# A GRU whose two batches go through each step together, with parts of the element work moved to GpSimd

### Which function is being tuned?

```python
def _L3_gnn_ref(x, in_mat, out_mat, ...):            # the GRU, T = 3 steps
    h = x
    for _ in range(T):
        a_in = jnp.einsum('nm,bmd->bnd', in_mat, h)
        a_out = jnp.einsum('nm,bmd->bnd', out_mat, h)
        av = jnp.concatenate([a_in, a_out], axis=-1)
        z = jax.nn.sigmoid(_lin(av, w3_w, w3_b) + _lin(h, u3_w, u3_b))
        r = jax.nn.sigmoid(_lin(av, w4_w, w4_b) + _lin(h, u3_w, u3_b))
        hv = jnp.tanh(_lin(av, w5_w, w5_b) + _lin(r * h, u5_w, u5_b))
        h = (1.0 - z) * h + z * hv
    return h
x = _layernorm(x + _L0_gnn_ref(x, L0_gnn_W, L0_gnn_a, L0_gnn_beta, adj))   # attention over adj
x = _layernorm(x + _L1_gnn_ref(x, adj, L1_gnn_Wq, L1_gnn_Wk, L1_gnn_Wv))   # masked relation, times v
x = _layernorm(x + _L2_gnn_ref(x, adj, L2_gnn_weight, L2_gnn_bias))        # norm_adj @ (x @ W) + bias
x = _layernorm(x + _L3_gnn_ref(x, adj, adj, ...))
```

### What was edited?

The GRU's tiles hold both graphs of a pair side by side. A weight product is made for 512 moving columns, one PSUM bank for each half i of the output features; the aggregation still multiplies 256 columns. The elementwise work goes by feature half i, both graphs in one instruction. The state update is written as (z-1)h, made ahead of the candidate, and (z+1) times candidate, with 0.5 folded into the weights. In layer 1 relation and value are one product with 512 moving columns. The low part of the whole new state (1,024 columns) goes from VectorE to GpSimd, and the u3 product waits for it only with its last four multiplications. Layer 2's scaled rows are written once by ScalarE, copied by ScalarE for the high part, and GpSimd makes their low part, where VectorE scaled and subtracted. GpSimd also takes over the negated mean and a scaling of layer 0. All orders are rewritten: a turn now holds the three GRU steps of pair g-2, the end of layer 1 and layer 2 of pair g-1, and layer 0 and the start of layer 1 of pair g.

```diff
+        def banks(name, columns=512):
+            return [ctx.enter_context(nc.psum_tensor(f"{name}{b}", [P, columns], F32)) for b in range(BG)]
+
+        pF, pA, pR = banks("front", 1024), banks("aggregate"), banks("gates")
...
+        XH = sb("XH", [P, BG * NT, D])
+        XR = sb("XR", [P, BG * NT, D])
+        YO = sb("YO", [P, BG * NT, D])
+        hN = split("hN", [P, DT, BG * NT, P])
+        hT = sb("hT", [P, DT, BG * N])
+        hTs = split("hTs", [P, DT, BG * N])
+        aT = split("aT", [P, DT, BG * N])
+        tr = sb("tr", [P, DT, BG * N])
+        tz = sb("tz", [P, DT, BG * N])
+        rh = sb("rh", [P, DT, BG * N])
+        rhs = split("rhs", [P, DT, BG * N])
+        keep = sb("keep", [P, DT, BG * N])
+        hv = sb("hv", [P, DT, BG * N])
...
+        halved = dict(u3=0.5, w4=0.5, w34=0.5, w5=0.5, u5=0.25)
...
+            def weighted(o, w, i, ks, right, start, stop):
+
+                return passes(o, [cut(w, k, i * P, i * P + P) for k in ks], [cut(right, k, 0, BG * N) for k in ks],
+                              start, stop)
...
+            def l1_rel_and_v(g, b):
+                s = f[b]
+                first(pe, g, c["matrix_lo"], made("w4"))
                 pe.wait_ge(s["part_hi"], parted(g, "yT"))
                 pe.wait_ge(s["part_lo"], parted(g, "yT"))
-                product(pF[b], xT[b], yT[b], N).then_inc(s["front_psum"], 1)
-
-            def l1_v(g, b):
-                s = f[b]
-                first(pe, g, c["matrix_lo"], made("wv"))
-                pe.wait_ge(s["rel_masked"], g + 1)
-                product(pF[b], xT[b], wv, D).then_inc(s["front_psum"], 1)
+                for i in range(NT):
+                    mm = passes(pF[b][:, i * 512:i * 512 + 512], [cut(xT[b], k, i * P, i * P + P) for k in range(DT)],
+                                [cut(yv[b], k, 0, N + D) for k in range(DT)], True, True)
+                mm.then_inc(s["front_psum"], 1)
...
-            def gate_u3(g, b, t):
-                s = f[b]
-                pe.wait_ge(s["hT_hi"], 3 * g + t + 1)
-                pe.wait_ge(s["hT_lo"], 3 * g + t + 1)
-                once(pe, s["z_ready"], 2 * (3 * g + t))
-                product(pR[b], u3, hTs[b], N, True, False)
...
-            def candidate_rh(g, b, t):
-                s = f[b]
-                pe.wait_ge(s["rh_hi"], 3 * g + t + 1)
-                pe.wait_ge(s["rh_lo"], 3 * g + t + 1)
-                product(pH[b], u5, rhs[b], N, False, True).then_inc(s["hv_psum"], 1)
-
-            def h_to_N(g, b, t):
-                s = f[b]
-                pe.wait_ge(s["h_new"], 3 * g + t + 1)
-                transpose_tiles(pA[b], hT[b]).then_inc(s["hN_psum"], 1)
...
+            def aggregate(g, t, i, adj):
+                pe.wait_ge(h[i]["hN_hi"], 3 * g + t + 1)
+                pe.wait_ge(h[i]["hN_lo"], 3 * g + t + 1)
+                pe.wait_ge(h[i]["hT_taken"], g + 1)
+                for b in range(BG):
+                    mm = passes(pA[i][:, b * N:b * N + N],
+                                [(hN[0][:, i, b * NT + k, :], hN[1][:, i, b * NT + k, :]) for k in range(NT)],
+                                [cut(adj, k, 0, N) for k in range(NT)], b == 0, True)
+                mm.then_inc(h[i]["a_psum"], 1)
+
+            def gate_u3_hi(g, t):
+
+                pe.wait_ge(l["hT_hi"], 3 * g + t + 1)
+                for i in range(DT):
+                    once(pe, h[i]["z_ready"], 3 * g + t)
+                    for k in range(DT):
+                        for w in range(2):
+                            pe.matmul(pR[i][:, :], u3[w][:, k, i * P:i * P + P], hTs[0][:, k, :],
+                                      start=k == 0 and w == 0, stop=False, skip_group_check=True)
+
+            def gate_u3_lo(g, t):
+                pe.wait_ge(l["hT_lo"], 3 * g + t + 1)
+                for i in range(DT):
+                    for k in range(DT):
+                        pe.matmul(pR[i][:, :], u3[0][:, k, i * P:i * P + P], hTs[1][:, k, :], start=False, stop=False,
+                                  skip_group_check=True)
+
+            def gate_r_both(g, t):
+                pe.wait_ge(h[0]["a_hi"], 3 * g + t + 1)
+                pe.wait_ge(h[0]["a_lo"], 3 * g + t + 1)
+                for i in range(DT):
+                    weighted(pR[i][:, :], w4, i, (0,), aT, False, False)
+
+            def gate_r(g, t, i):
+                pe.wait_ge(h[1]["a_hi"], 3 * g + t + 1)
+                pe.wait_ge(h[1]["a_lo"], 3 * g + t + 1)
+                weighted(pR[i][:, :], w4, i, (1,), aT, False, True).then_inc(h[i]["r_psum"], 1)
+
+            def candidate_a(g, t):
+                for i in range(DT):
+                    pe.wait_ge(h[i]["a_hi"], 3 * g + t + 1)
+                    pe.wait_ge(h[i]["a_lo"], 3 * g + t + 1)
+                for i in range(DT):
+                    weighted(pA[i][:, :], w5, i, (0, 1), aT, True, False)
+
+            def gate_z(g, t, i):
+                pe.wait_ge(h[i]["r_ready"], 3 * g + t + 1)
+                weighted(pR[i][:, :], w34, i, (0, 1), aT, False, True).then_inc(h[i]["z_psum"], 1)
+
+            def candidate_rh_both(g, t):
+                pe.wait_ge(h[0]["rh_hi"], 3 * g + t + 1)
+                pe.wait_ge(h[0]["rh_lo"], 3 * g + t + 1)
+                for i in range(DT):
+                    weighted(pA[i][:, :], u5, i, (0,), rhs, False, False)
+
+            def candidate_rh(g, t, i):
+                pe.wait_ge(h[1]["rh_hi"], 3 * g + t + 1)
+                pe.wait_ge(h[1]["rh_lo"], 3 * g + t + 1)
+                weighted(pA[i][:, :], u5, i, (1,), rhs, False, True).then_inc(h[i]["hv_psum"], 1)
+
+            def h_to_N(g, t, i):
+                pe.wait_ge(h[i]["h_new"], 3 * g + t + 1)
+                for q in range(BG * NT):
+                    mm = pe.transpose(pA[i][:, q * P:q * P + P], hT[:, i, q * P:q * P + P], ident[:, :])
+                mm.then_inc(h[i]["hN_psum"], 1)
...
+                    at(1, l1_turn_rel, 0)
+                    at(2, x3_to_T, 0)
+                    at(2, x3_to_T, 1)
+                    at(1, l1_out, 0)
+                    at(2, aggregate, 0, 0, adj)
+                    at(2, aggregate, 0, 1, adj)
+                    at(1, l1_turn_rel, 1)
+                    at(2, gate_u3_hi, 0)
+                    at(1, l1_out, 1)
+                    at(2, gate_u3_lo, 0)
+                    at(2, gate_r_both, 0)
+                    at(2, gate_r, 0, 0)
+                    at(2, gate_r, 0, 1)
+                    at(2, candidate_a, 0)
+                    at(2, gate_z, 0, 0)
+                    at(2, gate_z, 0, 1)
+                    at(1, l2_aggregate, 0, adj)
+                    at(2, candidate_rh_both, 0)
+                    at(2, candidate_rh, 0, 1)
+                    at(2, candidate_rh, 0, 0)
+                    at(1, l2_aggregate, 1, adj)
+                    at(1, l2_out, 0)
                     at(2, h_to_N, 0, 1)
+                    at(2, h_to_N, 0, 0)
+                    at(0, l0_s2_rows, 0)
...
+            def l2_x_scaled(g, b):
                 first(act, g, c["dinv_ready"], 1)
                 act.wait_ge(f[b]["x2_ready"], 2 * g + 2)
                 for k in range(NT):
-                    act.activation(hs[b][0][:, k, :], X2[b][:, k, :], ACT.Copy,
-                                   scale=dinv[:, k:k + 1]).then_inc(f[b]["part_hi"], 1)
+                    act.activation(XD[b][:, k, :], X2[b][:, k, :], ACT.Copy,
+                                   scale=dinv[:, k:k + 1]).then_inc(f[b]["xd_ready"], 1)
+
+            def l2_x_hi(g, b):
+                act.wait_ge(f[b]["xd_ready"], 2 * g + 2)
+                copy(flat(hs[b][0]), flat(XD[b])).then_inc(f[b]["part_hi"], 1)
 
...
+            def gate_r(g, t, i):
                 first(act, g, c["bias_ready"], 3)
-                act.wait_ge(s["r_psum"], 3 * g + t + 1)
+                act.wait_ge(h[i]["r_psum"], 3 * g + t + 1)
+                act.activation(tr[:, i, :], pR[i][:, :], ACT.Tanh, bias=br[:, i:i + 1],
...
+            def hT_hi(g, t):
                 for i in range(DT):
...
+                copy(flat(hTs[0]), flat(hT)).then_inc(l["hT_hi"], 1)
+
+            def hN_hi(g, t, i):
+                act.wait_ge(h[i]["hN_psum"], 3 * g + t + 1)
+                copy(hN[0][:, i, :, :].rearrange("p q c -> p (q c)"), pA[i][:, :]).then_inc(h[i]["hN_hi"], 1)
...
-            def l2_x_lo(g, b):
-                s = f[b]
-                dve.wait_ge(s["part_hi"], parted(g, "x2"))
-                for k in range(NT):
-                    dve.scalar_tensor_tensor(hs[b][1][:, k, :], X2[b][:, k, :], dinv[:, k:k + 1],
-                                             f32(hs[b][0][:, k, :]), ALU.mult, ALU.subtract).then_inc(s["part_lo"], 1)
...
-            def diff(g, b, t):
-                n = 3 * g + t
-
-                dve.wait_ge(f[b]["hv_ready"], 2 * n + 2)
-                dve.tensor_tensor(flat(rh[b]), flat(hv[b]), flat(hT[b]), ALU.subtract).then_inc(f[b]["diff_ready"], 1)
-
-            def gated(g, b, t):
```

(102 more changed lines are left out.)

1170 lines of the change are left out of this document (566 added, 604 removed).

### Where does the old version spend its time?

The page is one execution under the profiler, slowest core; times in us unless marked ns, Lnnn a source line. Parts: engine busy times, 40 slices in busy tenths (PEclk is TensorE's granted clock), DMA queues, the critical chain, the costliest instruction groups (busy, mean ns, idle before and its releaser), DMA issues.

```text
span 1322.4 us, 29203 instructions
## 1 busy us (share of the span) xinstructions
PE 1256.5 (95%) x10473; PEld 1236.5 (94%) x10473; DVE 1088.8 (82%) x2629; ACT 911.3 (69%) x2027; POOL 403.6 (31%) x553
## 2 busy tenths in 40 slices
PE   4579999999999999999999999999999999999996
PEld 3579999999999999999999999999999999999986
DVE  7668888888888888888888888888888888888754
ACT  4466776767677676776767677676767767686654
POOL 1322331423324142332424333242333324233200
PEclk9879999999999999999999999999999999999998
DMA  4000010000001000000100000010000001000000
GB/s 143 17 17 17 17 33 1 33 17 24 24 14 34 0 32 16 24 24 3 44 0 32 16 24 24 0 48 0 32 16 24 24 0 40 8 24 8 17 17 18
DMA packets 27124, 29.86 MB, mean 23 GB/s; under 512 B 3280, under 2 KB 22224, under 8 KB 27088
## 3 DMA queue, kind: packets, MB, share of 16 engines
q1 hardware_dynamic: 27088, 29.37, 6.7%
HBM read 12.59 MB, written 8.39 MB: 16 GB/s over the span
## 4 chain that ended last, share of the span: by engine, by line
PE 58%; issue 19%; DVE 9%; POOL 7%; ACT 5%; SPq 1%; DMA 0%; POOLq 0%; ACTq 0%; DVEq 0%
PE front L319 19%; PE gates L319 17%; PE candidate L319 13%; PE aggregate L319 5%; PE aggregate L338 3%; PE front L338 2%; DVE rh L1250 2%; POOL ln L1463 2%; POOL pt_lo L1451 1%; POOL hs_lo L1451 1%; ACT hv L843 1%; DVE hs_lo L1203 1%; DVE hT L1255 1%; ACT X L749 1%; SPq L230 1%
## 5 line engine op out<-in xcount | busy, mean ns | idle before, releaser
L319 PE MATMUL gates<-aT_hi,w_hi 128*128 128x256 f32 x768 | 219.9, 286 | 8.7 <-DVE aT_lo L1090 8.1
L319 PE MATMUL gates<-aT_lo,w_hi 128*128 128x256 f32 x768 | 214.4, 279 | 0.0
L319 PE MATMUL gates<-aT_hi,w_lo 128*128 128x256 f32 x768 | 214.3, 279 | 0.0
L1461 POOL TENSOR_TENSOR ln<-mv,eps 128x2 f32<-128x2 f32 x128 | 42.7, 334 | 525.2 <-DVE ln L1101 522.0
L319 PEld LDWEIGHTS gates<-aT_hi,w_hi 128*128 128x128 f32 x768 | 144.6, 188 | 13.1 <-ACT aT_hi L678 7.0
L843 ACT ACTIVATE hv<-candidate,bh 128x256 f32<-128x256 f32 x192 | 80.5, 470 | 97.6 <-PE candidate L319 97.6
L319 PEld LDWEIGHTS gates<-aT_lo,w_hi 128*128 128x128 f32 x768 | 144.6, 188 | 0.0
L319 PEld LDWEIGHTS gates<-aT_hi,w_lo 128*128 128x128 f32 x768 | 144.3, 188 | 0.0
L749 ACT ACTIVATE X<-Y,ln 128x256 f32<-128x256 f32 x192 | 105.1, 596 | 46.8 <-POOL ln L1465 45.6
L319 PE MATMUL candidate<-aT_hi,w_hi 128*128 128x256 f32 x384 | 111.2, 289 | 0.4 <-issue 0.3
L825 ACT ACTIVATE tr<-gates,br 128x256 f32<-128x256 f32 x192 | 80.1, 468 | 45.4 <-PE gates L319 44.0
(11 more groups left out here) (189 smaller groups left out, 4674.6 us busy)
## 6 DMA issues: line engine op xcount, KB each, us to landing
X<-in_x_dram SPq DMA_DIRECT2D x32, 256.0 KB, 2.7
XR<-X SPq DMA_DIRECT2D x32, 256.0 KB, 2.3
out_dram<-YO SPq DMA_DIRECT2D x32, 256.0 KB, 2.2
tz<-in_L_gnn_w_w_dram SPq DMA_DIRECT2D x1, 512.0 KB, 7.4
tr<-in_L_gnn_w_w_dram SPq DMA_DIRECT2D x1, 512.0 KB, 7.9
rh<-in_L_gnn_w_w_dram SPq DMA_DIRECT2D x1, 512.0 KB, 8.4
hv<-in_L_gnn_W_dram SPq DMA_DIRECT2D x1, 256.0 KB, 2.8
arow<-in_L_gnn_a_dram SPq DMA_DIRECT2D x2, 128.0 KB, 3.7
```

Source lines behind the costliest of these rows:

```text
L319: mm = pe.matmul(o, l, r, start=start and j == 0, stop=stop and j == len(terms) - 1, skip_group_check=True)
L1461: pool.tensor_tensor(small[:, 0, :], means[:, :, 1], eps[:, :], ALU.add).then_inc(ready, 1)
```

### How fast was the old version?

| | us |
|---|---|
| median of 3 runs | 1323.34 |
| lowest and highest run | 1322.99 and 1325.23 |
| the profiled execution: its span | 1322.4 |
| TensorE busy, matmul | 1256.5 (95%), 10,473 instructions |
| TensorE busy, weight load | 1236.5 (94%) |
| VectorE busy | 1088.8 (82%) |
| ScalarE busy | 911.3 (69%) |
| GpSimd busy | 403.6 (31%) |
| DMA | 29.86 MB, mean 23 GB/s |

### What did the forecast say?

TensorE was taken to bound the kernel, busy 237.6 of every 240 us from 300 to 780 us. The sum was 1323 - 34 (join) + 5 (steady waits) + 12 (last turns) - 6 (given back) = 1300 us, range 1274 to 1326.

### Faster or slower?

New time over old: 1.0132, so slower.

The changed kernel takes 1340.99 us (median of 4 runs, 1340.49 to 1342.18); the kernel before, on the same chip, takes 1323.16 us (1322.13 to 1325.23). The ratio is 1.0132 [1.0119, 1.0145]: 1.3% slower. The profiled executions span 1338.7 us and 1322.4 us, and the 16.3 us between them are what the traces can explain.

What follows compares the result with a forecast made beforehand.

Steps and rivals of the forecast that it cites:

- The gain of the join: GRU and layer 1 relation with value: 3,264 joined pairs save 10.4 ns each, 34 us; bounds 0 to 67 us.
- The last turns: Last turns: little work fills the wait after each candidate once the two batches no longer stagger; adds 12 us.
- The steady turns: Next pairs' layers 0 to 2 fill lockstep waits, 5 us over all turns; leaner ScalarE and VectorE give back perhaps 6.
- GpSimd's low part off the path: State's low part on GpSimd: about 3 us a step, under the transposes, aggregation and high terms of u3.
- The strongest way to a slower end: 512 columns every 234 ns save nothing; lockstep waits, 1.5 us in 16 turns, join the tail's 12: 1359 us; any slower end 0.11.

Runs made afterwards that it cites:

- the cruder order: Kernel before with only its last pair's GRU in lockstep, started after the pair before it had ended its GRU: 1338.88 us, ratio 1.013.
- The best of my orders: Changed kernel, last pair staggered by graph and begun under the end of the pair before, that pair's norm in a ScalarE gap: 1336.26 us, ratio 1.0097.
- two variants of the other: Changed kernel, 512-column products split into two of 256, term by term (1354.01 us) or all terms for the first half, then the second (1354.49 us).

### Why was the prediction wrong?

The main cause: the join of two 256-column multiplications into one of 512, which was to save 34 us, saves some 6.5, because in the GRU, where 2,880 of the 3,264 pairs are, one of 512 columns starts every 233.0 ns and two of 256 every 233.9. The regrouping that made the join possible, both graphs in lockstep and one pair's GRU behind the other, costs more than that: about 10 us in the last turns, 4 in the first, and 8 in the transposes of the fourteen steady turns. Only the first of these costs was in the sum. Added up, -7 for the join in the steady turns, +8 for their transposes, +3 for their other products, +4 in the first turns and +10 in the last are 18 us, beside 16.3 us of span (1338.7 against 1322.4) and 17.8 in the medians; it closes to some 2 us. The sizes of the join and of the last turns rest on experiments, those of the first turns and of the transposes are read from the two traces alone.

**The gain of the join (predicted 34 us): mis-sized.** The prediction took 107 ns for the columns of a 256-column multiplication at 2.4 GHz, called the other 10 of the measured 117 a fixed cost for each instruction, and let the join save it in all 3,264 pairs. In the GRU there is no such saving: 512 columns start every 233.0 ns, 256 every 117.0, that is 0.455 and 0.457 ns a column. A pair saves 0.9 ns there, 2.6 us over 2,880 pairs. In layer 1 it is what was forecast, 227.4 ns for 2 x 118.7, 10.0 ns a pair, but only 384 pairs have it: 3.8 us. Together this is about 6.4 us; with the stops behind the products it is 0.48 us in each turn of 78. Why 512 columns take 227.4 ns in one place and 233.0 in the other stays open. The saving measured is near the lower end of the 0 to 67 us which the prediction gave as bounds; it put its number in the middle of them without a row. Its range didn't follow its own bounds either: with nothing saved its sum gives 1334 us, above the 1326 where the range ends. With the joined products split in two again the changed kernel took 1354.0 us, 13 more: 236.5 ns a pair in the GRU, 239.8 in layer 1. So the join does help, more in this layout than the comparison of the two kernels shows, and never by 34 us.
The Trainium skill, "TensorE: Matmul & The Clock Gate", section "Back-to-back issue gap", gives for one isolated multiplication N/2.4 + 2.5 ns at the warm clock, by which a pair is estimated at 218.3 ns, one of 512 columns at 215.8, and the join at 2.5 ns (8 us for 3,264 pairs). The small saving agrees with the GRU in this trace (0.9 ns) and not with layer 1 (10.0 ns); the GRU's intervals themselves are 7 to 8% longer (117.0 and 233.0 ns), and the 131 ns that the section names as sustained for 512 columns isn't seen. The measurement decides.

**The last turns (predicted +12 us): right in kind, close in size.** The changed kernel loses 9.6 us from 90% of the work to the end. In the last turns TensorE waits 11.3 us for state updates, where the kernel before waits 4.2, and spends 10.2 us at the lower level of the clock (granted 0.50) where the kernel before spends 3.4, which is some 3 us more, an estimate. In the kernel before, with only the last pair put in lockstep behind the pair before it, 1338.9 us were measured, 16.2 more: lockstep without work to fill it costs as much as the whole change. With the last pair of the changed kernel staggered again and begun under the end of the pair before, and a norm moved into an idle stretch of ScalarE, 1336.3 us were measured, 4.7 less than the changed kernel; the lag grew by 3.8 us there from 90% of the work on, and the granted clock stayed at 1.00. Stagger alone (1342.3 us) and stagger begun early with the norm at the very end (1341.6 us) gave nothing back. Where the waits fell on the border of two pairs, the granted clock fell too, to 0.89 and 0.77 in two stretches of 10 us, and to 0.50 in the cruder order.

**The steady turns (predicted +5 us of waits, -6 us given back): both there, in other places.** The waits of TensorE named in the trace between 100 and 1180 us fell from 12 to 5 us, so the leaner VectorE gave back its 6 or 7 us. But the turn got 0.25 us longer, not shorter: transposes and the stops behind them take 0.58 us more in each turn, one of them, half a microsecond, the same in every turn, because the transposes of layer 2's result wait for a bank that the last state of the pair before leaves. Over fourteen turns they eat the join's saving. This is read from the traces; no run moved these transposes.

**The first turns (not in the sum): +4 us.** The new order runs layer 0 of the second pair ahead of the first pair's GRU, where its chains have nothing under them: TensorE waits 7.1 and 3.6 us there, is busy for 20.4 of 32 us where it was 26.5, and the GRU's first aggregation starts at 90.9 us instead of 82.2. This is read from the two traces and wasn't tried by an experiment.

**GpSimd's low part off the path: right.** 2,406 ns for the 1,024 columns (3 us was said), and no wait of TensorE names it. The Trainium skill, "GPSIMD Engine Reference", section 3.1 on elementwise work, has a tensor_tensor of 2,048 float32 columns take 1.96 times as long on GpSimd as on VectorE; with the same instruction moved to VectorE it took 1,226 ns, a ratio of 1.96, so the trace agrees. The kernel with it on VectorE took 1400.6 us, though part of that is where it stood in VectorE's order. With layer 2's rows scaled and subtracted on VectorE again it took 1357.6 us. So taking back either move cured nothing in the orders of the changed kernel.

**The strongest way to a slower end** in the prediction was that 512 columns cost just twice 117 ns and the waits of lockstep decide, at 1359 us. Half of its mechanism was measured: in the GRU 512 columns do cost nearly twice 117 ns, and lockstep waits decide the last turns. The other half wasn't: it put 24 us of lockstep waits into the steady turns, where the other pairs' layers fill nearly all of them (5 us of waits there in all), and it came out 18 us too high. It was given a small chance though the row at hand, one interval at one width, spoke for it as much as for the gain.

**Still open.** The best of my orders is 13.5 us above the kernel before, 11.9 us in span. In its trace 5.5 lie in the first turns, 2.6 in the steady ones and 3.8 in the last; they weren't followed further. The change was tested with its low part and its layer 2 form taken back in orders written for the new form only, so what each would be worth in an order of its own isn't known. The new form of the state update and the two small pieces of layer 0 on GpSimd weren't taken back at all. Nor is it known why one of 512 columns starts 5.6 ns sooner in layer 1 than in the GRU.

### What carries over to other kernels?

One interval at one width doesn't split into a cost for each column and a cost for each instruction: measure a second width of the same kind of multiplication before counting instructions saved on a full TensorE as time. The kernel before had none (its only 128-column ones are transposes), and then the whole of the bounds belongs in the range. Putting two independent chains in lockstep to get wider instructions uses up the work that each had under the other's latencies; in the middle of a pipeline other stages replace it, at its ends and at the borders between items little does, so sum those up first, step by step. When the ends are staggered again, look for what else stands in the in-order queues: moving one norm of four activations from the end of ScalarE's order into a gap of it was worth 4 to 5 us.

### What did the runs show of the hardware?

- The GRU's multiplications of 128x128 weights in fp32r started every 117.0 ns at 256 columns and every 233.0 ns at 512, at the granted clock 1.00 (the 2.4 GHz level): 0.457 and 0.455 ns a column, and 0.9 ns for a whole extra instruction. In layer 1 the same forms started every 118.7 and 227.4 ns, where the extra instruction costs 10.0 ns.
- The same 256-column multiplications of the GRU started every 117.0 ns in one kernel and every 118.3 ns in two variants of the other, with the same forms of instruction. Over 5,760 of them that is 7.5 us. The cause wasn't found.
- The granted clock fell to its lower level (0.50) for 6.8 us, from 1262.7 us on, in and behind a wait of TensorE, which was busy for 5.7 us from 1255 to 1265. Multiplications of 256 columns started every 0.213 us at that level instead of every 0.117. With the same stretch 8.4 us busy it stayed at 1.00. It didn't fall each time: in 8 us with 5.6 us busy, from 1301 us on, it stayed at 1.00.
- 1,024 columns of a subtraction took 2,406 ns on GpSimd and 1,226 ns on VectorE.
